# Softmax attention: one merged order for TensorE, and the values of one unit at a time

**Profile.** How to read it: one execution, slowest core, us unless ns; L and a number is a source line. 1 busy time by engine, 2 the same in 40 slices (tenths; PEclk the granted TensorE clock), 3 DMA queues, 4 the chain that set the end, 5 groups by cost and what they waited for, 6 DMA issues and landing times. The chain is left out here.

```text
span 3118.7 us, 54423 instructions
## 1 busy us (share of the span) xinstructions
PE 2967.0 (95%) x18200; PEld 2358.2 (76%) x18200; DVE 1589.4 (51%) x2742; ACT 1436.3 (46%) x2510; POOL 1413.0 (45%) x1243
## 2 busy tenths in 40 slices
PE   7799999989999999999999998999999999999958
PEld 6444444448888888888888887888888888888856
DVE  6677777716633444443444446433444443444468
ACT  5266666644444444444444443444444444444421
POOL 5411111123455555555455554555555555455531
PEclk9799999989999999999999998999999999999969
DMA  4411212011111111111111111111111111111121
GB/s 142 118 27 27 39 27 38 16 32 45 55 47 44 37 45 42 37 47 51 37 44 44 37 64 65 40 51 44 37 44 44 37 44 49 42 42 46 60 79 55
DMA packets 102712, 149.58 MB, mean 48 GB/s; under 512 B 24228, under 2 KB 44452, under 8 KB 102376
## 3 DMA queue, kind: packets, MB, share of 16 engines
q1 hardware_dynamic: 102632, 148.52, 16.3%
HBM read 129.74 MB, written 18.35 MB: 47 GB/s over the span
## 5 line engine op out<-in xcount | busy, mean ns | idle before, releaser
L1869 PE MATMUL bank<-l_xC,l_w_T 128*128 128x512 f32 x2304 | 561.7, 392 | 0.0
L1869 PEld LDWEIGHTS bank<-l_xC,l_w_T 128*128 128x128 f32 x2304 | 427.8, 188 | 88.0
L1869 PE MATMUL bank<-l_xT,l_w_T 128*128 128x512 f32 x1728 | 453.0, 400 | 6.6 <-DVE l_gT L1762 6.6
L798 DVE TENSOR_REDUCE att_max<-bank 128x1 f32<-128x640 f32 (+6 forms) x352 | 346.0, 1025 | 115.6 <-PE bank L838 112.3
L761 ACT ACTIVATE att_exp<-bank 128x512 f32<-128x512 f32 x576 | 322.3, 597 | 176.1 <-PE bank L853 170.0
L1762 DVE TENSOR_TENSOR l_kT<-bank,l_qT 128x512 f32<-128x512 f32 x128 | 88.6, 692 | 576.5 <-PE bank L1869 576.5
L1838 PEld LDWEIGHTS bank<-l_v_T,l_xT 128*128 128x128 f32 x3072 | 375.3, 190 | 7.4 <-issue 5.0
L1838 PE MATMUL bank<-l_v_T,l_xT 128*128 128x256 f32 x3072 | 376.6, 285 | 4.4 <-PEq L1022 2.7
L1869 PEld LDWEIGHTS bank<-l_xT,l_w_T 128*128 128x128 f32 x1728 | 310.3, 188 | 69.7 <-DVE l_gT L1762 12.7
L1884 PE MATMUL bank<-l_o_T,l_y_hi 128*128 128x512 f32 x1024 | 323.8, 392 | 0.0
L1604 POOL TENSOR_TENSOR l_qd<-l_qT,l_q_decay 128x1024 f32<-128x1024 f32 x64 | 151.9, 2374 | 371.9 <-ACT l_qT L1667 371.9
(11 more groups left out here) (281 smaller groups left out, 5065.3 us busy)
## 6 DMA issues: line engine op xcount, KB each, us to landing
l_w_raw<-in_L_attn_qkv_w SPq DMA_DIRECT2D x196, 256.0 KB, 2.8
l_w_raw<-in_L_attn_gate_w SPq DMA_DIRECT2D x66, 256.0 KB, 2.7
l_o_raw<-in_L_attn_out_w SPq DMA_DIRECT2D x33, 512.0 KB, 3.5
query_parts<-att_exp SPq DMA_DIRECT2D x48, 128.0 KB
att_QT<-query_parts SPq DMA_DIRECT2D x16, 384.0 KB, 5.6
X<-x_rows SPq DMA_DIRECT2D x3, 2048.0 KB, 13.5
X<-in_L_attn_x SPq DMA_DIRECT2D x4, 1024.0 KB, 10.2
att_QT<-query_parts SPq DMA_DIRECT2D x16, 256.0 KB, 5.6
```

What stands on the lines that cost most here:

```text
L798: dve.tensor_reduce(mx[:, g % 2, heads[0]:heads[-1] + 1, q], columns(slot, q, len(heads), step), AX_X, ALU.max).then_inc(s_read, 1)
L1869: mm = pe.matmul(ps_p[p_bank(event)][:, :], w[:, SLOT[pair], LEFT[i], P * c:P * c + P], quarter(i, x, xc, c), start=(n == 0 and i in (1, 6 ...
```

**Starting point.**

- median of 3 runs: 3120.35 us (3117.82 to 3122.42)
- the profiled execution: 3120.49 us, span 3118.7 us
- softmax attention, first maximum to the last `back`: 121.6 to 676.6 us
- PE busy in the span: 2967.0 us (95%)
- DVE, ACT, POOL busy: 1589.4 (51%), 1436.3 (46%), 1413.0 (45%)

**Task.**

```
xq = rope((x @ Wq) as 32 heads of 16);  xk = rope((x @ Wk) as 8 heads of 16);  xv = (x @ Wv) as 8 heads
scores = xq xk^T / sqrt(16), causal                   # four query heads share one key head
out = softmax(scores) @ xv @ Wo                       # 2 batches x 8 key heads = 16 groups
```

**Modification.** The list is no longer written by steps. Every event gets a place on one axis that counts units, and the list is sorted by place. Score step j of unit U stands at U + j/4. The values of U stand at U + 2.625, so one unit's values come in every unit, between the third and the fourth score step. A maximum stands where its share of the columns read so far falls, moved ahead by one group and 2.5 units, so wide maxima get more room than narrow ones. A `keep` follows its last values by 1.1 units, a `back` by 1.6.

```
-        LEAD = 10
+        MAX_LEAD, VALUES_LAG = 2.5, 1.625
...
-        def batch_end(U):
-
-            return U // 2 * 2 + 3
-
-        ORDER, at = [], 0
-        for U in range(ALL):
-            g, u = divmod(U, NU)
-            for j in range(REP):
-                i = REP * U + j
-                ahead = (i + LEAD) * (NS + 1) // (REP * NU) + NS + 1 + TURN_AFTER
-                while at < min(ahead, len(stream)):
-                    ORDER.append(stream[at])
-                    at += 1
-                ORDER.append(("score", U, j))
-            for W in range(max(0, U - 4), U):
-                if batch_end(W) == U:
-                    ORDER.append(("values", W))
...
+        def columns_read(event):
+            if event[0] == "turn_max":
+                return 3 * P
+            q, heads, _ = SLOTS[event[2]]
+            return P + len(heads) * (q + 1) * P
+
+        placed, read = [], 0
+        in_group = sum(columns_read(e) for e in stream) // GROUPS
+        for event in stream:
+            placed.append((NU * read / in_group - NU - MAX_LEAD, 0, event))
+            read += columns_read(event)
+        placed += [(U + j / REP, 1, ("score", U, j)) for U in range(ALL) for j in range(REP)]
+        placed += [(U + 1 + VALUES_LAG, 2, ("values", U)) for U in range(ALL)]
+        for G in range(GROUPS):
+            summed = [NU * G + HALF_DONE[half] + 1 + VALUES_LAG for half in range(2)]
+            placed += [(summed[half] + 1.1, 3, ("keep", G, half)) for half in range(2)]
+            placed.append((summed[1] + 1.6, 4, ("back", G)))
+        ORDER = [event for _, _, event in sorted(placed, key=lambda one: one[0:2])]
```

**Effect.** The kernel now needs 0.82% less time.

The changed kernel takes 3092.8 us (median, 3091.04 to 3095.35) where the one before takes 3119.59 beside it: a ratio of 0.9918 [0.9904, 0.9931], 26.8 us less. The profiled execution took 3091.87 us, 28.6 less than that of before. It was forecast faster, at 3084.5; the gain is three quarters of the forecast one.

A forecast was written before the change was run, and what follows sets the result against it. PE was taken to have most work, 27.4 of 31.9 us a group, starving ACT and DVE during values. Front 2.9, middle 26.3, tail 5.8 and end 1 sum to 36.0 us less: 3084.5 us, range 3056 to 3114.

The forecast's parts named there:

- The sign of being wrong: Mechanism is wrong if a pair of units with wide maxima still takes 7 us with values one unit at a time.
- The unit: One unit on PE in the new order, from values to values, with mean maxima and no `back`: 3.17 us.
- The middle: First score step to last `turn_max`: 132.5 units at 3.31 us plus 1.6 of wait, 440.3 us, 26.3 us less.
- Tail: Scores and values alone after the last `turn_max`: 3.37 us a unit, 38.8 us for 11.5 units, 5.8 us less.
- the same mixture: In the tail, units stay 29% at the lower clock and 71% at full clock: 3.37 us a unit with the `back`.
- all at full clock would be 10 less: Alternative case for the stretch of scores and values alone: no unit at the lower clock, 10 us less.
- Front and end: First score step behind 30 maxima steps, not 33, 2.9 us earlier; two units' values behind the last score step, 1 less.
- With wide maxima DVE paces: In the kernel before, DVE sets the pace where maxima are wide: a pair of units takes 6.96 us.
- the order doesn't matter: Rival: two-deep buffers set the pace, a group stays at 31.9 us, 3115 us in all; chance 0.08.
- PE close to its own work: Rival: waits for ACT and slots mostly vanish, 28.2 us a group, 3061 us in all; chance 0.14.
- The late DMA: Rival: maxima's DMA lands late, first score step of 15 groups waits 1.1 us, 3102 us in all; chance 0.12.
- The clock in the middle: Rival: clock falls to 1.2 GHz there, 5.9 us a unit; in a quarter of units, 3170 us; chance 0.06.

The follow-up runs named there:

- e1: Changed kernel's list for values, `keep` and `back` (one unit at a time), with the maxima where the kernel before had them: 3103.24 us, ratio 0.9955.
- e10: As e9, but a maximum's share counts one mask for each head and the maxima stand 0.9 units further ahead: 3120.2 us, ratio 1.0004.
- e12: Changed kernel with all maxima an eighth of a unit earlier (lead 2.625 for 2.5): 3090.0 us, ratio 0.9905.
- e3: Changed kernel with a maximum's share counting one mask of 128 columns for each head instead of one for each step: 3102.55 us, ratio 0.9950.
- e4: Changed kernel with every `back` moved ahead of the maximum that precedes it: 3093.86 us, ratio 0.9920.
- e2: Changed kernel's maxima, but values of two units in a batch, with `keep` and `back` where the kernel before had them: 3109.39 us, ratio 0.9968.
- e6: Kernel before with only the last `turn_max` moved four score steps and a batch of values back: 3114.95 us, ratio 0.9988.
- e14: Kernel before with VectorE reducing only the first half of each maximum's columns (maxima wrong): 3098.09 us, ratio 0.9932.
- e8: Changed kernel with VectorE reducing only the first half of each maximum's columns (maxima wrong): 3073.71 us, ratio 0.9856.
- e13: As e3, with the maxima half a unit further ahead (lead 3.0): 3086.46 us, ratio 0.9890.
- e9: Changed kernel with two score steps directly behind each batch of values, one directly ahead of the next, maxima in the gaps: 3107.63 us, ratio 0.9968.

**Why the prediction was right, and where it was not.**

- **Sign and mechanism: right, as far as the runs separate it.** e1 shows the values of one unit at a time, with their `keep` and `back`, alone taking 0.87 of the 1.09 us off a group. Before the runs of exponentials behind a batch or a `back` ACT stands 0.68 to 1.19 us in the group shown, where it stood 1.58 to 3.00 (242 to 307 us before); 0.5 was forecast. The sign of being wrong did not come: two units without `back` or change of groups take at most 6.62 us (307.70 to 314.32). The size of a batch is not all: six orders with single units and score steps a quarter of a unit apart take 30.40 to 31.34 us a group and the two with pairs 31.82 and 31.9, but e10, with single units and its score steps moved, takes 32.40.
- **The unit: right as a number, in part by luck.** 3.17 us was worked out for a unit with 2500 columns of maxima and masks, the mean. The seven units without extras in the group shown average 3.16, but they hold 2249 columns on average; the two with 2560 take 3.23 (304.47 to 307.70) and 3.34 (310.98 to 314.32).
- **The middle: mis-sized**, 26.3 us forecast and 11.6 measured. The step that failed is the price of a unit, "The sum is 3.17 us", which has too little wait in it. Its work is 2.96 us (4 x 0.22 + 2.44 x 0.43 + 1.03), so it leaves 0.21 for waits. The eight units without the `back` lie near a straight line, from 3.01 us with 1792 columns to 3.98 with 3712; at 2500 it gives 3.30 us, an estimate, so the waits are 0.34: 0.13 above the forecast, 1.2 us a group. The `back`, of which 0.2 was to be hidden, hides nothing and waits 0.31 for its slot: its unit holds 3072 columns, which by the line take 3.60 without it, so it costs 1.09 rather than 0.89 (0.93 in e12). These are 1.4 us a group, where 0.4 was set aside for slots. 3.423 x 132.5 + 1.71 is 455.3, against 455.03 measured, so nothing else is missing. Maxima are not spread evenly, but that moves time from unit to unit more than it costs any: the unit of 3.98 us at the change of groups lies near the line, and spreading them alone, as e3 does, gains nothing. e4 shows that the `back`'s wait is not got back by moving it.
- **Tail: mis-sized**, 5.8 us forecast and 11.1 measured. The step that failed is "the same mixture" of clocks. The unit at full clock was right (2.87 forecast, 2.89 measured), and so nearly was the one at the low clock (4.3; 4.19 in e1), but the changed kernel had none at the low clock. The case "all at full clock would be 10 less" came true, and the tail's one `back` (at 625.97) costs nothing: its unit takes 2.89 us like the others. Pairs fell to the low clock in all four tails that have them: before, e2, e6 and e14, with batches of 2.90 to 3.55 us where the others take 1.92 or 1.93. Single units kept full clock to the end in five tails (after, e3, e8, e12, e13) and fell for five batches in e1, three and part of a fourth in e9 and one in e4 and e10 (1.94 where the others take 1.07). That pairs lose more is shown; what makes a single unit fall is open. The wait ahead of the tail is excluded for pairs by e6, and in e4 it is the same 1.71 us as in the changed kernel.
- **Front and end: right**, within 0.5 us. That the whole came within 8.3 us of the forecast is in part luck: the tail gave 5.3 us more than was reckoned for, against the 14.7 that the middle lacked, and four of nine orders with single units did not keep the clock there. Two small slips in the working, 28.5 + 0.89 + 0.1 (29.5, not 29.4) and 0.42 + 6 x 0.567 (3.8, not 3.9), change nothing at this size.
- **"With wide maxima DVE paces": wrong.** e14 shows that ACT does, even there. It did not enter the sum, since there DVE stood with 2.55 us below the unit's 3.17; but the sign of the profile to watch, a pair of 7 us, named the wrong engine.
- **The rivals.** That the order doesn't matter is excluded by the result; PE close to its own work too, as a group takes 30.81 us and not 28.2. The late DMA does not show after, but does in e3. The clock in the middle stayed at 1.00, so the smaller batches cost no clock there; in the changed kernel's tail it is 1.00 where it was 0.84, but in e1's it is 0.77. The Trainium skill (Perfetto Trace Analysis, Matmul Optimizations) asks for matmuls back to back in batches. By that rule the clock in the middle was at risk; the trace after does not bear it out.

**What to carry to other kernels.**

A batch on the engine that feeds two others can starve both for its length, and here two-deep buffers did not make it up; try to cut such batches, but not below what the array does side by side. Before units are said to take what was forecast, check that they hold what it was worked out for, and halve the work of an engine before calling it the pace: a long run without a gap may only be work that was held up. An order has phases: mending one piece's place (e3, e4, e9) moved the wait or made it worse, while mending two together (e13) gave 6 us more.

**What the runs showed of the hardware.**

- Four matmuls of values for two heads take 0.98 us and eight for four heads 1.00: so the four strips of 32 rows seem to run side by side.
- From a score step to the one that reuses its bank there are 1.07 to 1.08 us where ACT stands idle at the first (611.08 to 612.16 after, 625.31 to 626.38 in e6): score step, exponential and release follow one another.
- In the tail, where score steps and values alternate without maxima, TensorE's clock fell from 2.4 to 1.2 GHz for a while in all four orders with pairs and in four of nine with single units, and in the other five not at all: the same instructions, placed differently.
